# Another first pair of attention tiles, tasks split finer, and the mask and the deviation moved on GpSimd, in a fused two-layer kernel

**Profiler page.** One profiled execution on the slowest core, in us unless ns is written; L12 is line 12 of the kernel. 1 busy time (PEld: TensorE's weight loads), 2 busy tenths in 40 slices (PEclk: granted clock), 3 DMA queues, 4 the chain that ended last, 5 costly groups with the idle time before them and its releaser, 6 DMA issues.

```text
span 83.3 us, 1692 instructions; the slowest of 8 cores (81.8 to 83.3 us)
## 1 busy us (share of the span) xinstructions
PE 74.7 (90%) x609; PEld 51.2 (61%) x609; DVE 53.7 (64%) x147; ACT 40.6 (49%) x102; POOL 26.0 (31%) x60
## 2 busy tenths in 40 slices
PE   4999999799799999789699978977999999989793
PEld 1369798577297986426467547456677564756650
DVE  1120279879939641107699389898699975995670
ACT  1511005236756877611938857449755344375220
POOL 6950031441997699500010150075100020000220
DMA  1988977783100012000000000000000000000003
GB/s 28 275 128 281 348 140 69 214 345 55 9 5 13 0 33 65 0 0 0 0 0 8 0 4 0 8 0 0 0 0 8 0 0 0 0 0 0 8 0 125
DMA packets 3927, 4.52 MB, mean 54 GB/s; under 512 B 1778, under 2 KB 2895, under 8 KB 3919
## 3 DMA queue, kind: packets, MB, share of 16 engines
q1 hardware_dynamic: 3631, 4.33, 20.1%
q10 hardware_dynamic: 288, 0.09, 0.7%
HBM read 3.87 MB, written 0.26 MB: 50 GB/s over the span
## 4 chain that ended last, share of the span: by engine, by line
PE 66%; DVE 18%; ACT 8%; issue 4%; POOL 1%; DVEq 0%
PE PS L841 8%; DVE neg_max L582 7%; PE PS L890 6%; PE PS L849 4%; PE PS L996 4%; PE PS L1019 4%; PE PS L983 4%; PE PS L904 3%; ACT probs L776 3%; PE PS L1099 3%; PE PS L1075 3%; PE PS L944 3%; DVE probsT L600 2%; PE PS L1084 2%; PE PS L1138 2%
## 5 line engine op out<-in xcount | busy, mean ns | idle before, releaser
L386 POOL TENSOR_TENSOR rstd<-ve,half_neg 128x2 f32<-128x2 f32 (+1 forms) x12 | 7.9, 659 | 35.2 <-DVE ve L686 24.5
L582 DVE TENSOR_REDUCE neg_max<-PS 128x1 f32<-128x1024 f32 (+1 forms) x8 | 9.7, 1217 | 4.7 <-PE PS L983 4.7
L776 ACT ACTIVATE probs<-PS,neg_max 128x1024 f32<-128x1024 f32 (+1 forms) x8 | 8.9, 1114 | 4.9 <-DVE neg_max L582 4.9
L841 PE MATMUL PS<-warm 128*128 128x512 bf16 x28 | 9.2, 469 | 2.2 <-DVE warm L506 1.2
L512 DVE BATCH_NORM_STATS2 stats<-PS 128x6 f32<-128x256 f32 x18 | 6.9, 422 | 3.0 <-PE PS L890 1.5
L996 PE MATMUL PS<-score_rhs,probs 128*128 128x128 f32 (+1 forms) x64 | 8.2, 271 | 0.6 <-ACT probs L776 0.6
L996 PEld LDWEIGHTS PS<-score_rhs,probs 128*128 128x128 f32 (+1 forms) x64 | 6.7, 140 | 3.3 <-issue 1.8
L841 PEld LDWEIGHTS PS<-warm 128*128 128x128 bf16 x28 | 3.1, 114 | 6.4 <-issue 2.2
L785 ACT ACTIVATE probsT<-PS 128x512 f32<-128x512 f32 (+1 forms) x8 | 4.5, 564 | 4.5 <-PE PS L996 4.5
L890 PE MATMUL PS<-score_rhs,xT 128*128 128x206 f32 x32 | 6.4, 343 | 0.1
L1019 PE MATMUL PS<-probsT,values 128*32 128x64 f32 (+1 forms) x160 | 4.4, 249 | 1.7 <-DVE probsT L600 1.6
(11 more groups left out here) (134 smaller groups left out, 148.9 us busy)
## 6 DMA issues: line engine op xcount, KB each, us to landing
xT<-in_xT SPq DMA_DIRECT2D x4, 256.0 KB, 5.4
w_qkv<-in_w_qkv SPq DMA_DIRECT2D x1, 832.0 KB, 9.6
w_o<-in_w_o SPq DMA_DIRECT2D x1, 512.0 KB, 12.0
w_out<-in_w_out SPq DMA_DIRECT2D x1, 512.0 KB, 12.4
w<-in_w SPq DMA_DIRECT2D x1, 256.0 KB, 3.1
out<-res SPq DMA_DIRECT2D x2, 128.0 KB, 1.7
qT<-qT SPq DMA_DIRECT2D x1, 144.0 KB, 2.4
v_b<-in_v_b SPq DMA_DIRECT2D x1, 128.0 KB, 9.4
```

What stands on the lines that cost most here:

```text
L386: return pool.tensor_tensor(dst, src, half_neg[:, 0:n], ALU.pow)
L582: dve.tensor_reduce(neg_max[0:m, t:t + 1], PS[0:m, s_banks(t), :].rearrange("p b k -> p (b k)"), X_AXIS, ALU.max, negate=True).then_inc(s_ ...
L776: act.activation(probs[0:m, t % 4, :], PS[0:m, s_banks(t), :].rearrange("p b k -> p (b k)"), ACT.Exp, bias=neg_max[0:m, t:t + 1], accum_ou ...
L841: pe.matmul(PS[:, bank, :], warm[:, 0:P], warm[:, :], start=True, stop=True)
```

**Old kernel.**

| | before |
|---|---|
| median of 3 runs | 85.0 us (84.8 to 85.07) |
| the profiled execution's own time | 85.12 us |
| its span, slowest core (others 81.8 to 83.3) | 83.3 us |
| TensorE busy | 74.7 us (90%) |
| VectorE busy | 53.7 us (64%) |
| ScalarE busy | 40.6 us (49%) |
| GpSimd busy | 26.1 us (31%) |
| chain that ended last | PE 66%, DVE 18%, ACT 8%, issue 4%, POOL 1% |
| granted TensorE clock | 1.00 on every core |

**Reference program.**

```python
x = x + xattn0(layernorm(x), ctx)     # one head, 77 keys, softmax
x = x + ffn0(layernorm(x))            # in truth self-attention: 8 heads of 32, 1024 keys; four segments of
                                      # 256 rows use 256, 128, 64, 32 of the normed columns; output product
x = x + xattn1(ctx, ctx, layernorm(x))  # 16 heads of 16, 77 keys, mask, output product and bias
x = x + x @ weight.T + pooled(x) @ disha
```

**Patch.** The first pair of attention tiles becomes heads 0 and 1 of the first 128 row positions (two full tiles); the pair with the mixed tile becomes the second. Turning a tile and multiplying by the values become two tasks each (one for each half of the keys); the mask product ("mk"), maximum and subtraction ("em", "es"), sum and reciprocal ("dn", "ri"), moments and centring ("m2", "cn") and the last transposes ("xt") become tasks of their own; all lists are put in another order. GpSimd's mask rows ("ma") go behind the last second-norm power ("r1", 3). The square root of ve1 is the product of ve1 with its inverse square root, in place of a second power, and this group ("gr") goes ahead of the third first-norm power. In the diff below unchanged code is left out.

```diff
-WARM_UP = 9
+WARM_UP = 10
...
-TILES = [[(0, P, 0, P)], [(1, P, 0, OWN), (5, 0, OWN, OWN)], [(0, 0, 0, P)], [(1, 0, 0, P)], [(2, 0, 0, P)],
+TILES = [[(0, 0, 0, P)], [(1, 0, 0, P)], [(0, P, 0, P)], [(1, P, 0, OWN), (5, 0, OWN, OWN)], [(2, 0, 0, P)],
          [(3, 0, 0, P)], [(4, 0, 0, OWN), (6, 0, OWN, OWN)], [(7, 0, 0, OWN)]]
 NT = len(TILES)
 ROWS_OF = [sum(n for _, _, _, n in parts) for parts in TILES]
 PAIRS = NT // 2
-EQUAL = [OWN, P, P, OWN]
+EQUAL = [P, OWN, P, OWN]
 O_HEADS = [(0, 1), (2, 3), (4, 7), (6, 5)]
-OUT_PARTS = {1: [(0, 0, OWN, 0, P, 0), (0, OWN, P, 0, OWN, 0)],
-             0: [(1, 0, P, 0, P, 0), (2, 0, P, 0, P, 1), (0, OWN, P, OWN, OWN, 3), (3, 0, P, 0, OWN, 2), (3, 0, OWN, OWN, OWN, 3)]}
+OUT_PARTS = {1: [(1, 0, OWN, 0, P, 0), (1, OWN, P, 0, OWN, 0)],
+             0: [(0, 0, P, 0, P, 0), (2, 0, P, 0, P, 1), (1, OWN, P, OWN, OWN, 3), (3, 0, P, 0, OWN, 2), (3, 0, OWN, OWN, OWN, 3)]}
...
-ORDER_PE = [("fill", 1), ("sw", 0), ("sb", 0), ("sc", 0), ("fill", 1), ("mix", 0), ("sc", 1), ("kv", 0), ("sc", 2),
-            ("pt", 0), ("x1", 0), ("fill", 1), ("fill", 1), ("fill", 1), ("fill", 1), ("fill", 1), ("fill", 1),
-            ("sc", 3), ("pt", 1), ("nt", 0), ("x1", 1), ("vp", 0), ("pt", 2), ("kp", 0), ("x1", 2), ("pt", 3),
-            ("nt", 1), ("x1", 3), ("qp", 0), ("kp", 1), ("nt", 2), ("nt", 3), ("vp", 1), ("kp", 2), ("kp", 3)]
-ORDER_DVE = [("sw", 0), ("sb", 0), ("st0", 0), ("mix", 0), ("as", 0), ("st0", 1), ("pn", 0), ("st0", 2), ("as", 1),
-             ("st1", 0), ("pn", 1), ("no", 0), ("st0", 3), ("as", 2), ("st1", 1), ("pn", 2), ("as", 3), ("pn", 3),
-             ("no", 1), ("st1", 2), ("st1", 3), ("no", 2), ("vo", 0), ("no", 3), ("vo", 1)]
-ORDER_ACT = [("sw", 0), ("ex", 0), ("kv", 0), ("pt", 0), ("ex", 1), ("no", 0), ("pt", 1), ("nt", 0), ("ex", 2),
-             ("pt", 2), ("ex", 3), ("no", 1), ("pt", 3), ("kh", 0), ("nt", 1), ("no", 2), ("qh", 0), ("no", 3),
-             ("nt", 2), ("kh", 1), ("nt", 3), ("kh", 2), ("kh", 3)]
-
-
-ORDER_POOL = [("r0", 0), ("r0", 1), ("r0", 2), ("r1", 0), ("r0", 3), ("ma", 0), ("r1", 1), ("kb", 0), ("r1", 2),
-              ("r1", 3), ("gr", 0), ("wf", 0), ("kb", 1), ("rw", 0), ("rw", 1), ("xo", 0), ("lp", 0), ("rw", 2),
-              ("xo", 1), ("rw", 3), ("lp", 1)]
-LOOP_PE = [("fill", 1), ("sc", 0), ("vp", 2), ("vp", 3), ("tu", 0), ("sc", 1), ("tu", 1), ("rr", 0), ("wf", 1),
-           ("pv", 0), ("tu", 2), ("sc", 2), ("rr", 1), ("tu", 3), ("pv", 1), ("tu", 4), ("op", 0), ("sc", 3),
-           ("tu", 5), ("rr", 2), ("zT", 0), ("pv", 2), ("tu", 6), ("e", 0, 0), ("e", 0, 1), ("tu", 7), ("rr", 3),
-           ("op", 1), ("pv", 3), ("tt", 0, 0), ("oz", 1), ("tt", 0, 1), ("rx", 0, 0), ("tp", 0, 0), ("tp", 0, 1),
-           ("zT", 1), ("rx", 0, 1), ("e", 1, 0), ("e", 1, 1), ("wt", 0, 0), ("fill", 1), ("wt", 0, 1), ("tt", 1, 0),
-           ("ff", 0), ("rx", 1, 0), ("tt", 1, 1), ("tp", 1, 0), ("rx", 1, 1), ("tp", 1, 1), ("wt", 1, 0),
-           ("wt", 1, 1), ("ff", 1), ("fill", 1), ("fill", 1), ("fill", 1), ("fill", 1), ("fill", 1), ("fill", 1),
-           ("fill", 1), ("fill", 1), ("fill", 1)]
-LOOP_DVE = [("mx", 0), ("mx", 1), ("vo", 2), ("tu", 0), ("rc", 0), ("vo", 3), ("mx", 2), ("tu", 1), ("mx", 3),
-            ("rc", 1), ("at", 0), ("tu", 2), ("mx", 4), ("tu", 3), ("mx", 5), ("wf", 0), ("at", 1), ("tu", 4),
-            ("rc", 2), ("op", 0), ("mx", 6), ("tu", 5), ("mx", 7), ("at", 2), ("rc", 3), ("tu", 6), ("e", 0, 0),
-            ("tu", 7), ("e", 0, 1), ("dn", 0, 0), ("at", 3), ("oh", 1), ("dn", 0, 1), ("op", 1), ("n1", 0, 0),
-            ("n1", 0, 1), ("e", 1, 0), ("e", 1, 1), ("uT", 0), ("dn", 1, 0), ("dn", 1, 1), ("n1", 1, 0),
-            ("n1", 1, 1), ("x3", 0), ("uT", 1), ("x3", 1), ("ff", 0), ("ff", 1)]
+ORDER_PE = [("sw", 0), ("sc", 0), ("sb", 0), ("fill", 1), ("sc", 1), ("mix", 0), ("fill", 1), ("sc", 2), ("pt", 0),
+            ("x1", 0), ("kv", 0), ("fill", 1), ("fill", 1), ("sc", 3), ("pt", 1), ("nt", 0), ("x1", 1), ("vp", 0),
+            ("pt", 2), ("kp", 0), ("nt", 1), ("x1", 2), ("pt", 3), ("qp", 0), ("x1", 3), ("kp", 1), ("nt", 2),
+            ("vp", 1), ("nt", 3), ("kp", 2), ("kp", 3)]
+ORDER_DVE = [("sw", 0), ("st0", 0), ("sb", 0), ("as", 0), ("st0", 1), ("pn", 0), ("mix", 0), ("as", 1), ("st0", 2),
+             ("st1", 0), ("pn", 1), ("no", 0), ("st0", 3), ("as", 2), ("st1", 1), ("pn", 2), ("as", 3), ("no", 1),
+             ("pn", 3), ("vo", 0), ("st1", 2), ("no", 2), ("st1", 3), ("no", 3), ("vo", 1)]
+ORDER_ACT = [("sw", 0), ("ex", 0), ("pt", 0), ("ex", 1), ("kv", 0), ("no", 0), ("pt", 1), ("nt", 0), ("ex", 2),
+             ("no", 1), ("pt", 2), ("ex", 3), ("kh", 0), ("pt", 3), ("nt", 1), ("no", 2), ("qh", 0), ("kh", 1),
+             ("no", 3), ("nt", 2), ("nt", 3), ("kh", 2), ("kh", 3)]
+
+
+ORDER_POOL = [("r0", 0), ("r0", 1), ("r1", 0), ("gr", 0), ("r0", 2), ("r0", 3), ("r1", 1), ("xo", 0), ("kb", 0),
+              ("r1", 2), ("r1", 3), ("ma", 0), ("wf", 0), ("rw", 0), ("xo", 1), ("rw", 1), ("rw", 2), ("kb", 1),
+              ("lp", 0), ("rw", 3), ("lp", 1)]
+LOOP_PE = [("fill", 1), ("sc", 0), ("vp", 2), ("vp", 3), ("fill", 1), ("tu", 0, 0), ("tu", 0, 1), ("sc", 1),
+           ("tu", 1, 0), ("tu", 1, 1), ("rr", 0), ("wf", 1), ("pv", 0, 0), ("tu", 2, 0), ("tu", 2, 1), ("pv", 0, 1),
+           ("sc", 2), ("tu", 3, 0), ("rr", 1), ("tu", 3, 1), ("pv", 1, 0), ("pv", 1, 1), ("tu", 4, 0), ("tu", 4, 1),
+           ("op", 0), ("sc", 3), ("rr", 2), ("tu", 5, 0), ("tu", 5, 1), ("zT", 0), ("pv", 2, 0), ("pv", 2, 1),
+           ("tu", 6, 0), ("mk", 0, 0), ("tu", 6, 1), ("e", 0, 0), ("mk", 0, 1), ("e", 0, 1), ("tu", 7, 0),
+           ("tu", 7, 1), ("rr", 3), ("op", 1), ("pv", 3, 0), ("pv", 3, 1), ("tt", 0, 0), ("oz", 1), ("tt", 0, 1),
+           ("tp", 0, 0), ("rx", 0, 0), ("tp", 0, 1), ("zT", 1), ("mk", 1, 0), ("rx", 0, 1), ("e", 1, 0),
+           ("mk", 1, 1), ("e", 1, 1), ("wt", 0, 0), ("wt", 0, 1), ("fill", 1), ("xt", 0), ("tt", 1, 0), ("ff", 0),
+           ("tt", 1, 1), ("rx", 1, 0), ("tp", 1, 0), ("fill", 1), ("rx", 1, 1), ("tp", 1, 1), ("wt", 1, 0),
+           ("wt", 1, 1), ("fill", 1), ("fill", 1), ("xt", 1), ("ff", 1), ("fill", 1), ("fill", 1), ("fill", 1),
+           ("fill", 1), ("fill", 1), ("fill", 1), ("fill", 1), ("fill", 1)]
+LOOP_DVE = [("mx", 0), ("mx", 1), ("vo", 2), ("tu", 0), ("vo", 3), ("rc", 0), ("mx", 2), ("mx", 3), ("tu", 1),
+            ("tu", 2), ("wf", 0), ("rc", 1), ("at", 0), ("mx", 4), ("tu", 3), ("mx", 5), ("at", 1), ("rc", 2),
+            ("op", 0), ("tu", 4), ("m2", 0), ("cn", 0), ("mx", 6), ("tu", 5), ("mx", 7), ("rc", 3), ("tu", 6),
+            ("em", 0, 0), ("at", 2), ("es", 0, 0), ("em", 0, 1), ("tu", 7), ("es", 0, 1), ("dn", 0, 0), ("at", 3),
+            ("ri", 0, 0), ("dn", 0, 1), ("oh", 1), ("op", 1), ("m2", 1), ("cn", 1), ("n1", 0, 0), ("ri", 0, 1),
+            ("n1", 0, 1), ("em", 1, 0), ("es", 1, 0), ("em", 1, 1), ("uT", 0), ("es", 1, 1), ("dn", 1, 0),
+            ("ri", 1, 0), ("dn", 1, 1), ("ri", 1, 1), ("n1", 1, 0), ("n1", 1, 1), ("x3", 0), ("uT", 1), ("x3", 1),
+            ("ff", 0), ("ff", 1)]
 LOOP_ACT = [("ex", 0), ("ex", 1), ("tu", 0), ("tu", 1), ("rr", 0), ("ex", 2), ("ex", 3), ("tu", 2), ("rr", 1),
-            ("tu", 3), ("ex", 4), ("ex", 5), ("tu", 4), ("tu", 5), ("rr", 2), ("zT", 0), ("ex", 6), ("ex", 7),
-            ("tu", 6), ("zb", 0), ("tu", 7), ("rr", 3), ("e", 0, 0), ("e", 0, 1), ("tt", 0, 0), ("tt", 0, 1),
-            ("rx", 0, 0), ("zT", 1), ("rx", 0, 1), ("zb", 1), ("e", 1, 0), ("tt", 1, 0), ("e", 1, 1), ("tt", 1, 1),
+            ("tu", 3), ("ex", 4), ("ex", 5), ("tu", 4), ("rr", 2), ("tu", 5), ("ex", 6), ("zT", 0), ("ex", 7),
+            ("tu", 6), ("zb", 0), ("rr", 3), ("tu", 7), ("e", 0, 0), ("e", 0, 1), ("tt", 0, 0), ("tt", 0, 1),
+            ("rx", 0, 0), ("zT", 1), ("rx", 0, 1), ("zb", 1), ("e", 1, 0), ("e", 1, 1), ("tt", 1, 0), ("tt", 1, 1),
             ("rx", 1, 0), ("rx", 1, 1), ("x3", 0), ("x3", 1)]
...
             def factors():
-
-                pool.memset(half_pos[:, :], 0.5).then_inc(half_ready, 1)
                 pool.wait_ge(ve1_done, 1)
                 power(rstd_y[:, :], ve_y[:, :], OWN_TILES).then_inc(ry_done, 1)
-                pool.wait_ge(half_ready, 2)
-                pool.tensor_tensor(dev1[:, :], ve1[:, 0], half_pos[:, :], ALU.pow).then_inc(dev_done, 1)
+                pool.wait_ge(rs1_done, 1)
+                pool.tensor_tensor(dev1[:, :], ve1[:, 0], rstd1[:, 0], ALU.mult).then_inc(dev_done, 1)
                 pool.wait_ge(ry_done, 1)
                 pool.tensor_scalar(both1[:, :], rstd_y[:, :], 1.0, None, ALU.add).then_inc(both_done, 1)
                 pool.wait_ge(dev_done, 1)
...
+                elif kind == "m2":
                     dve.wait_ge(x2_ready, 2 * (n + 1))
                     last_moments("m2", n)
-
+                elif kind == "cn":
+                    dve.wait_ge(mv2_done, LAST_NORMS.index(("m2", n)) + 1)
```

(73 more changed lines are left out.)

**After the run.** Change in run time: +0.78%.

| | before | after |
|---|---|---|
| median | 84.98 us (84.8 to 85.07) | 85.61 us (85.53 to 85.72) |
| ratio, 95% interval | | 1.0078 (1.0056 to 1.0100) |
| span of the profiled execution | 83.3 us | 83.9 us |
| TensorE / VectorE / ScalarE / GpSimd busy | 74.7 / 53.7 / 40.6 / 26.1 us | 74.9 / 54.1 / 40.6 / 25.4 us |
| granted TensorE clock | 1.00 | 1.00 |

The change costs 0.6 us. No engine's busy time rose by that much (TensorE's by 0.2, VectorE's by 0.4), so most of the loss is waiting, and the question is where. Single executions more than 1.5% above the fastest of the same kernel are left out of medians, ratios and ranges.

The account below looks back on a forecast made before the run. It took item 0's latency, then the attention's chain of scores, maxima and exponentials, then a full TensorE as bounds; 0.3 - 0.8 + 0.8 + 0.45 + 0.55 - 0.4 - 0.2 = +0.7, 0.6 taken: 85.6 us, range 84.5 to 86.3.

Parts of the forecast that it names:

- The front costs 0.3 us: Front half: item 0's later key/value copies delay the last score product, and VectorE's mix joins item 0's path: +0.3 us.
- what TensorE does from 22 to 34 us stays: Front half: TensorE works without a gap from 22 to 34 us, and its work there is unchanged.
- the shorter deviation on GpSimd: Front half: the cheaper deviation frees time on GpSimd, but not on the path that starts TensorE's full stretch.
- The exchange of pairs nets nothing: Attention: first pair's scores fall from 1.95 to about 1.14 us (-0.8), second pair's rise equally (+0.8), both openly waited for.
- the way to the other side: Attention: second pair's scores hide, half tasks fill TensorE's gaps (36 to 56 us): 84.4 us; faster by over 0.3%: 0.32.
- VectorE's order costs 0.45 and 0.55, less 0.4 taken up: Attention: maxima and subtractions moved ahead +0.45, copy of tile 4 +0.55; TensorE and ScalarE take up about 0.4.
- The copy of tile 4, put at 0.55: Attention, VectorE: this 0.69 us copy moves behind the exponential wait, before the maximum that began at 54.8 us: +0.55.
- the split tasks worth nothing: Late attention: TensorE is full up to 68 us, and the split tasks remove none of its work.
- The tail gains 0.2 us: Tail: two exponentials run back to back ahead of the turned copies, so the one at 73.8 us comes earlier: -0.2.

Follow-up runs that it names:

- both losses undone: Changed kernel with front half's lists as before, GpSimd's late tasks as changed, and VectorE's third-pair scaling ahead of the first cross-attention maximum: 84.66 us, ratio 0.9981.
- the same kernel with the stand-still mended: Changed kernel with the front half's lists as before, but GpSimd's tasks from (rw, 0) on in the changed order: 85.08 us, ratio 1.0024.

**Why the prediction was right in its number and wrong in most of its terms.**

The forecast was 85.6 us, slower by 0.7 of which 0.6 was taken; measured were 85.61 us against 84.98. The main cause of the loss is one that the forecast held to be half as large: the first attention scores start 0.57 us later, counted from each core's first score product with x, and that delay reaches the end whole. With the front half's lists put back and GpSimd's late tasks left as changed, the kernel took 85.08 us, and the end came 0.57 us earlier. More than half of that delay (0.32 us) is one product of VectorE that GpSimd's key blocks held up.

- *The front costs 0.3 us, by item 0's latency, and what TensorE does from 22 to 34 us stays.* The first half held in kind: the last score product with x waits for ScalarE's copy of the keys (18.10 us against 17.80), and the projections begin 0.21 us later. This part was read from the two traces and not undone alone. The second half is the step that failed. TensorE's work stayed, but it took longer from the first projections to the first attention scores (14.70 us against 14.36): VectorE's normalising product of item 3 (the last of four blocks of 256 rows) took 1.03 us in place of 0.32, as GpSimd's key blocks (1.22 us) had begun 0.37 us ahead of it, and TensorE's next turning, which needs it, began late. With the key blocks moved behind the mask rows, and nothing else, the product took 0.32 us, the first attention scores came 0.32 us earlier, and the kernel took 85.28 us. The forecast read the shorter deviation on GpSimd as time freed off the path, and did not ask beside what the key blocks would now run. The Trainium skill, "SBUF — State Buffer", section "Who interferes with whom", says that a VectorE instruction with two SBUF inputs contends with a GpSimd instruction that reads SBUF, and that of two contenders the one that issues first keeps the shared port while the other blocks. Both traces agree in kind: with GpSimd first VectorE's product ended at 26.95 us, 0.18 us after the key blocks (25.55 + 1.22), which is less than the 0.32 us it takes alone, so the rows do not show it held for their whole length; with VectorE first, in the kernel before, its product took 0.32 us and GpSimd's key blocks 1.36 instead of 1.22.
- *The exchange of pairs nets nothing, -0.8 and +0.8.* Right, and the best-measured step: the second pair's scores start 0.79 us earlier and end within 0.03 us of before, counted from the first attention scores. With the pairs exchanged back (and one opening fill fewer) the kernel took 85.48 us, and no milestone moved by more than 0.04 us. Of the way to the other side that was named, the longer scores hidden behind VectorE's copies did not happen; the half tasks that let TensorE fill its waits did, as the next step shows, a little behind the stretch that was named.
- *VectorE's order costs 0.45 and 0.55, less 0.4 taken up: +0.6.* Wrong. From the first attention scores to the first energies the change gains 0.29 us. The two maxima of the second pair now follow each other and end 0.64 us earlier (9.21 us after the first scores, before 44.71 + 1.22 - 36.08 = 9.85), which pays for the copy and the two subtractions behind them; the third pair's scores start 0.06 us earlier. The copy of tile 4, put at 0.55, is worth about the 0.15 us by which the maximum of tile 6 comes later: before, it had filled little of the wait for the exponential, as it waited 0.30 us for TensorE itself, began at 52.54 us and ended at 53.23, where the exponential and its sum were done at 52.62; most of it lay in front of that maximum already. The gain comes behind that maximum. The third pair's product with the values, 1.08 us, had stood whole behind VectorE's copy of tile 5, with TensorE idle for 0.69 us and the transposes of tile 6 behind it; now half of it runs ahead of the copy, and 0.65 us is left behind it. ScalarE's exponential of tile 6, which had stood 0.37 us behind a finished maximum because of the copy of zT (56.39 against 56.02 us), now starts 0.03 us behind its maximum. The transposes of tile 6 start 0.30 us earlier. This is read from the rows, and neither was undone alone. The forecast had TensorE full from about 56 to 68 us and the split tasks worth nothing; it was busy 11.29 of these 12 us. It added up what each move puts in front of the next, and not what it takes away.
- *Missed:* VectorE's scaling of the third pair's attention now stands behind the first maximum of the cross attention, and TensorE's turning of the last reciprocals and its output product of block 1 wait for it: +0.31 us at that product. With the two swapped back alone the kernel took 85.24 us and the output product came 0.32 us earlier, the end 0.24. The forecast had the order of the lists in hand, but followed only the chain of maxima, and these waits are not on it.
- *The tail gains 0.2 us.* Wrong: 12.92 us from the transposes of block 1 to the last result, before 12.94. The last exponential did start 0.16 us sooner and its turned copies ended 0.32 sooner, but the product that reads them stands behind the turning of the reciprocals, which came at the same time as before (7.92 us after the transposes, before 7.90).

So the measured sum is 0.57 - 0.29 + 0.31 = +0.59 us by the traces (0.63 by the medians), against 0.3 + 0.6 - 0.2 = +0.7 forecast. That the two agree is luck: an overcounted attention stood for an undercounted front and a missed wait. With both losses undone the kernel took 84.66 us, 0.19% under the kernel before (interval 0.02% to 0.37%): the stretch from the first attention scores to the first energies is a gain, which the forecast had as its main loss.

**What to carry to other kernels.**

When tasks of VectorE and GpSimd move in time, ask not only when each can start but what it will run beside: a full stretch of TensorE is full only as long as what feeds it keeps its old durations. When a task of a strict queue is moved, list every task of another engine that waits for it, and not only the chain that you follow. When a long task stands behind a copy of half its input, ask what splitting it lets run ahead of the copy. Where runs differ by less than the starts of their cores do, count from a fixed event on each core; here that gave differences to a few hundredths of a microsecond, and told three causes apart that together were 0.6 us.

**What the runs showed of the hardware that was not expected.**

- VectorE's product of two SBUF operands, 0.32 to 0.35 us otherwise, took 1.02 to 1.04 us on every core when GpSimd's 1.22 us operation on SBUF had begun 0.37 us earlier. With VectorE's begun 0.05 us ahead, it took 0.32 us and GpSimd's 1.36.
- With the front half's and all of GpSimd's lists of before in the changed kernel, TensorE stood 2.06 us before the turning of the third pair's reciprocals. In the profiled execution five of the eight cores then ran near half clock, 1.2 instead of 2.4 GHz, for a few microseconds (0.54 and 0.59 granted from 56.3 to 60.2 us on core 6; it had been busy 0.17 us of the 2 from 53 to 55, and 1.25 of the next 1.3). Those five reached the first energies 52.61 to 52.85 us after their first score product, the three at full clock at 51.32 to 51.37, the same kernel with the stand-still mended at 50.38. So the wait cost about 1.0 us, and the clock 1.3 to 1.5 more where it fell, of which 0.9 to 1.1 was left at the last result. In the other three executions it was four cores, not the same ones each time. Why it fell on some and not on others is open.
